# Cross attention of eight batches: straight-line programs, loads spread over the pairs, one key piece moved

## The edit

The programs of ScalarE, VectorE and TensorE have eight batches written out, with constants where the loop had registers. SyncE issues one context piece for the next batch after the first transpose of each of the pairs 0, 1 and 2, and the queries and the mask after that of pair 3; the fourth piece stays at pair 4. In pair 1 of each batch but the first, the key piece comes after the two value tiles, not before them.

```diff
@@ batch_steps
         out = (iteration(0, keys_of(1, 1) + values_of(9) + keys_of(1, 2) + values_of(10))
-               + iteration(1, keys_of(1, 3) + values_of(11, 12)))
+               + iteration(1, values_of(11, 12) + keys_of(1, 3)))
@@ cross_attention
-            def batches(eng, body):
-                body(Batch(0, 0, first=True))
-                with eng.Fori(0, (B - 2) // 2) as i:
-                    body(Batch(i * 2 + 1, 1))
-                    body(Batch(i * 2 + 2, 0))
-                body(Batch(B - 1, 1, more=False))
+            def batches(body):
+                for b in range(B):
+                    body(Batch(b, b % 2, first=b == 0, more=b < B - 1))
@@ SyncE
-                    if a.more:
-                        for j in range(SLOTS):
-                            sp.wait_ge(ctx_ready[j if j else NC - 1], b + 1)
-                            load_context(sp, io, keep, b + 1, j, j)
-                        sp.wait_ge(q_ready, b + 1)
-                        small(b + 1)
-                        sp.wait_ge(mask_ready, b + 1)
-                        mask(b + 1)
                     for p in range(NP):
                         if p or not a.first:
                             turn(a, p - 1, 1)
                         turn(a, p, 0)
                         if p == 1 and not a.first:
                             store(a)
+                        if p < SLOTS and a.more:
+                            sp.wait_ge(ctx_ready[p if p else NC - 1], b + 1)
+                            load_context(sp, io, keep, b + 1, p, p)
+                        if p == SLOTS and a.more:
+                            sp.wait_ge(q_ready, b + 1)
+                            small(b + 1)
+                            sp.wait_ge(mask_ready, b + 1)
+                            mask(b + 1)
@@ ScalarE, VectorE, TensorE
-                batches(act, body)
+                batches(body)
```

More of the change, by code:

```diff
@@ L647, in body @@
                             low_halves(a, s[1])
-                batches(dve, body)
+                batches(body)
             @block.tensor
@@ L720, in body @@
                             outputs(a, s[1])
-                batches(pe, body)
+                batches(body)
 class Norm:
```

## The program it belongs to

```python
q = _split_heads(Q @ WQ_w.T + WQ_b)      # Q = layernorm(x): (8, 64, 512), 16 heads of 32
k = _split_heads(K @ WK_w.T + WK_b)      # K = V = ctx_1024: (8, 1601, 512)
v = _split_heads(V @ WV_w.T + WV_b)
scores = jnp.einsum('bhqd,bhkd->bhqk', q, k) / jnp.sqrt(jnp.float32(D_K))
scores = jnp.where(mask == 0, jnp.float32(1e-09), scores)
attn = jax.nn.softmax(scores, axis=-1)
out = jnp.einsum('bhqk,bhkd->bhqd', attn, v)
...
x = x + (out @ WO_w.T + WO_b)
```

## The kernel as it stood

| what | value |
|---|---|
| median of three runs | 1494.58 us (1492.98 to 1496.24) |
| the profiled execution's own time | 1491.01 us |
| its span | 1489.2 us |
| granted TensorE clock, mean | 0.914 |
| TensorE (PE) busy | 1279.2 us, 86% |
| VectorE (DVE) busy | 903.6 us, 61% |
| ScalarE (ACT) busy | 840.6 us, 56% |
| cross attention's share of the span | from about 33 to 875 us |

### Its profile

How to read it: one execution, slowest core, us unless ns; L and a number is a source line. 1 busy time by engine, 2 the same in 40 slices (tenths; PEclk the granted TensorE clock), 3 DMA queues, 4 the chain that set the end, 5 groups by cost and what they waited for, 6 DMA issues and landing times. The chain is left out here.

```text
span 1489.2 us, 27916 instructions
## 1 busy us (share of the span) xinstructions
PE 1279.2 (86%) x11594; PEld 816.5 (55%) x11594; DVE 903.6 (61%) x1363; ACT 840.6 (56%) x1006; POOL 70.6 (5%) x39
## 2 busy tenths in 40 slices
PE   5899799799799798997999838949845689999995
PEld 3455455455455454554555424727525478888883
DVE  5437547457457366475575514533468788999992
ACT  3447557467467475575676632601205468888882
POOL 0000000000000000000000000001002101221110
PEclk9999999999999999999999958975877789999998
DMA  6525735634655645647254562491014369999991
GB/s 237 139 39 101 152 60 96 158 73 92 141 76 106 150 92 134 103 92 162 51 104 81 97 186 86 130 204 35 1 36 185 133 245 349 370 369 359 370 312 43
DMA packets 310381, 221.43 MB, mean 149 GB/s; under 512 B 233808, under 2 KB 268240, under 8 KB 310096
## 3 DMA queue, kind: packets, MB, share of 16 engines
q1 hardware_dynamic: 307392, 211.87, 53.1%
q0 software_dynamic: 2848, 7.60, 2.7%
HBM read 149.18 MB, written 16.78 MB: 111 GB/s over the span
## 5 line engine op out<-in xcount | busy, mean ns | idle before, releaser
L656 PE MATMUL x_ring<-ctx_s,wk_s 128*128 128x402 f16 x1536 | 277.1, 335 | 5.8 <-DVE ctx_s L122 2.7
L656 PE MATMUL x_ring<-wv_s,ctx_s 128*128 128x512 f16 (+1 forms) x1248 | 280.3, 379 | 0.0
L1467 DVE SCALAR_TENSOR_TENSOR e_w<-e_raw,e_w 128x2048 f16<-128x2048 f32 x90 | 204.0, 2284 | 27.7 <-ACT e_w L1463 27.7
L656 PEld LDWEIGHTS x_ring<-ctx_s,wk_s 128*128 128x128 f16 x1536 | 150.3, 98 | 124.8 <-issue 5.6
L656 PEld LDWEIGHTS x_ring<-wv_s,ctx_s 128*128 128x128 f16 (+1 forms) x1248 | 123.4, 99 | 139.9
L596 DVE CUSTOM_DVE_ANT_0 x_prob<-x_prob,x_mask 128x1601 f32<-128x1601 f32 x64 | 116.8, 1825 | 103.6 <-issue 103.6
L1463 ACT ACTIVATE e_w<-e_raw 128x2048 f16<-128x2048 f32 x90 | 169.5, 1902 | 0.0
L1675 PE MATMUL e_ps<-e_outT,e_w 128*128 128x128 f16 x2880 | 165.5, 220 | 2.6 <-DVE e_w L1467 1.4
L1675 PEld LDWEIGHTS e_ps<-e_outT,e_w 128*128 128x128 f16 x2880 | 163.4, 99 | 3.3 <-DVE e_w L1467 1.6
L656 PE MATMUL x_ps_s<-x_kT,x_q_s 128*128 128x402 f16 x768 | 153.8, 353 | 11.2 <-issue 9.2
L495 ACT ACTIVATE x_prob<-x_ps_s,x_shift 128x1608 f32<-128x1608 f32 x64 | 102.4, 1601 | 86.2 <-PE x_ps_s L656 86.0
(11 more groups left out here) (247 smaller groups left out, 1235.2 us busy)
## 6 DMA issues: line engine op xcount, KB each, us to landing
e_raw<-in_w SPq DMA_DIRECT2D x90, 1024.0 KB, 7.5
ctx_raw<-in_ctxT SPq DMA_DIRECT2D x32, 804.0 KB, 6.7
x_mask_raw<-in_mask SPq DMA_DIRECT2D x16, 400.2 KB, 10.1
x_probT<-x_prob_s SPq DMA_TRANSPOSE x128, 4.0
scratch_k_rel<-p_x SPq DMA_DIRECT2D x8, 256.0 KB, 4.3
scratch_k_rel<-p_attnT SPq DMA_DIRECT2D x8, 256.0 KB, 4.3
scratch_q_rel<-p_x SPq DMA_DIRECT2D x8, 256.0 KB, 4.1
k_rel<-scratch_k_rel POOLq DMA_DIRECT2D x2, 1024.0 KB, 13.8
```

The costliest lines, as they stand in the source:

```text
L656: last = nc.tensor.matmul(out, a(i), b(j), start=(start and n == 0), stop=(stop and n == 2))
L1467: self.nc.vector.scalar_tensor_tensor(out=self.part(n, 1), in0=self.raw[:, n % RAW], scalar=W_SCALE, in1=self.part(n, 0), op0=ALU.mult, op ...
```

## A guess before measuring

The prediction took TensorE to set the pace in the cross attention; 37 + 18 + 7 - 14 = 48 us saved gave a forecast of 1448 us, range 1438 to 1464 us.

## On the chip

The kernel now needs 3.9% less time.

The changed kernel takes 1437.38 us (median of 4 runs, 1429.99 to 1440.77) against 1495.41 us before (1492.98 to 1497.54): a ratio of 0.9606, 95% interval 0.9565 to 0.9646, or 58.0 us less (52.9 to 65.1 us by the interval).

The account below looks back on a forecast made before the run.

Parts of the forecast that it names:

- Four waits for the transposes: Cross attention, start of four batches: TensorE's wait for transposed probabilities plus low-clock products, some 9.2 us each, 37 us saved.
- Two jumps back of the loop: Cross attention, two other loop batches: gap of 4.67 us, low-clock scores, shorter transpose wait; about 9 us each, 18 us saved.
- New waits for the spread loads: Cross attention, four pairs a batch with one load ahead of their second transpose: 2 us a batch, 14 us lost.
- The rival case: Each of 28 pairs waits 2.5 us for its second transpose, 70 us against 62 won: about 1503 us; slower 0.03.
- The value tiles ahead of the key piece: Cross attention, last value tile ready before its product, next scores wait for key piece: 1 us a batch, 7 us saved.
- the total: Sum of the cross attention's savings and new waits: 37 + 18 + 7 - 14 = 48 us, nearly all on the path.

## Looking back

### Why the mechanism was right and the time fell just outside the range

**The main cause.** The main cause of the gain is that the queue no longer puts three context pieces, the queries and the mask, 3.3 MB (3 x 804 + 128 + 2 x 400 KB), ahead of the transposes that TensorE's next product waits for. Before, the product stood 7.5 to 7.7 us idle in four of the batches. With these loads alone put back into the changed kernel, the gap came back in all six later batches that load, 7.53 to 7.92 us each, the time of a batch rose from about 94.9 to 102.3 us wherever it holds such a gap, and the time from 1437.4 to 1482.1 us. With half of each context piece it was 4.15 to 4.60 us and the kernel took 1460.8 us. The loads hold the transpose up twice: with all of them ahead it is issued 5.2 us after its data are ready, and it lands 11.1 us after its issue in place of 5.1 to 5.2 us. The Trainium skill, page "DMA: Bandwidth & Descriptors", section "Queues, rings and completion order", says that each DMA engine takes the descriptors of one ring in their order. The trace agrees: the transpose landed after 11.1 us behind the loads and after 5.1 to 5.2 us without them.

**Four waits for the transposes at 9.2 us, 37 us: right.** In the kernel before, these four waits were 7.47 to 7.73 us of idle time each, as forecast, and the products behind them ran 1.4 to 2.6 us longer, where 1.6 us was forecast: 38 us in all. Those slower products belong to the wait: TensorE stood idle, its granted clock was then 0.50, its lower level of 1.2 GHz, and the product took 2.26 us, not 1.31. In the changed kernel the same place runs at 1.00 throughout.

**Two jumps back of the loop at 9 us, 18 us: right.** In the kernel before, the gap at the jump, the scores and key piece at the low clock behind it, and the shorter wait for the transposes add up to 10.3 us in one batch and 8.2 us in the other. With the loop alone put back, the two batches with a jump took 8.4 and 8.6 us more, the kernel 1451.6 us, and the other batches in the loop took 94.76 us on average against 94.87 us. So the loop's cost is its jump, a gap of 4.96 and 5.57 us on TensorE and products at the low clock behind it, and not the register waits within it, which showed only in the old order of key piece and value tiles (0.28 us a batch). The Trainium skill, page "Runtime: NRT & Kernel Launch", section "Instruction fetch mechanics", says that a taken branch to a target outside the pages held makes the engine wait for that page to be fetched by DMA. The trace agrees: seven instruction packets in the 8 us around the jump, one at the same part of that batch written out.

**The parts do not add up one by one.** Undone singly, the loads cost some 43 us in the cross attention, the jumps 17 and the key piece 6 to 7, together about 67, where the whole won 53.8. In the kernel before, a jump and the loads fell into the same two batches: there the wait for the transposes was only 2.68 and 0.97 us. Two whole waits at 9.2 us less these are some 15 us that the jump's gap hid, about the 13 us by which the parts exceed the whole. The prediction counted those two batches once, from their own rows, and so did not fall into this.

**New waits for the spread loads, 2 us a batch, 14 us: right.** They sit at the pair where the queries and the mask are loaded, 1.36 to 2.21 us in seven batches, 13.1 us, with 1.6 us of slower products behind the first of them, and are gone where the loads are back at the start of the batch. The pairs with a single context piece absorb it: their products show at most 0.55 us. The rival case, 2.5 us at each of 28 pairs and a slower kernel, did not come.

**The value tiles ahead of the key piece, 1 us a batch, 7 us: about right.** In the traces the waits for the last value tile and the key piece fell by 1.33 us a batch (1.69 + 0.27 us before, 0.27 + 0.36 us after), some 9 us in seven. With the key piece alone put back a batch took 1.0 us more.

**The step that failed is the total, which put all else at nothing.** The prediction summed its four terms to 48 us, took nothing else to change in the cross attention, and took the stages behind it to start earlier but to last as long as before. (From 1494.58 us that sum gives 1446.6 us, not the 1448 us that it forecast.) The kernel gained 58.0 us.

In the trace the cross attention won 53.8 us, 5.8 us more than the sum. Most of that can be found: 2.4 us at its start, some 2 us of the key piece and some 1.5 us of the waits and jumps beyond what was forecast, and 1.1 us of waits at pair 4 that went away; some 2 us more at the mask's pair and in the last batch count against them. The 2.4 us at the start may be chance: 1.4 us of them are the first scores, which ran at the low clock before (3.65 us) and not after (2.21 us), and took 3.13 and 3.18 us when only the loads or only the loop were put back.

The 53.8 us alone would have given some 1441 us, inside the range. The other 4.2 us lie beyond what the cross attention won in the trace, where the prediction allowed for nothing, and the range stopped at 1438 us, 0.6 us above the measured 1437.38 us. In the profiled pair the stages behind took 7.2 us less, all of it in one stretch of the self attention, where TensorE's clock rose from 0.50 to 1.00 after some 35 us and not after 55. That differs also between kernels with the same stages: the stretch stayed at 0.50 for some 56 us with all loads put back and for some 35 us with half of each context piece. So no run shows that the change shortens these stages. Whether the 4.2 us of the medians are this clock stays open, as unprofiled runs have no trace; each run's mean granted clock is on record, and in the changed kernel it was 0.935 in the profiled run of 1429.99 us and 0.925 to 0.930 in the three of 1437.06 to 1440.77 us. The 4.2 us also lie inside the interval of 52.9 to 65.1 us. So where the time fell against the end of the range is in part luck; that the sum was too small in the cross attention, apart from its start, is not.

### What to carry to other kernels

Look at what a queue holds ahead of a small transfer that the pacing engine waits for: a burst of bulk loads for much later work cost 7.5 to 7.9 us a batch there. The same loads, one at a time behind the urgent transfers, vanished into each step's slack where they were single pieces (at most 0.55 us), but not where the queries and two mask transfers stood together (1.4 to 2.2 us). When two costs fall into the same place, as a loop's jump and a load burst here, price the place from its own rows: undone one by one, the parts here summed to 67 us and the whole to 53.8. Leave room in a range for a later stage whose clock differs between runs of the same program.

### What the runs showed of the hardware that was not expected

A jump back of this loop over two batches cost 8.4 to 8.6 us, more than half of it as idle time (4.96 and 5.57 us) and most of the rest in products at the low clock behind it. The straight-line program also moves less instruction data, not more: 91 and 29 packets in the two instruction queues (1.49 and 0.24 MB) against 98 and 43 (1.61 and 0.35 MB) before, and 27112 instructions executed against 27916.

The clock can stay at 0.50 with TensorE busy nearly throughout (9.3 to 10 us of each 10): in the self attention of the kernel before for some 55 us, in that of the changed one for some 35, with the same instructions. The two profiled runs were 53.8 us apart at the start of that stretch and 61.0 us behind it. What decides it stays open.
